# One compare of two spread operands in place of three compares with a value per partition, in the one-hot columns of a graph network kernel

## The edit

For each window the three compares that write `low_hot`, one for each chunk, each with one value per partition from `keys`, become one compare over all three chunks. It reads two tensors, both spread by a stride of zero: the 128 column numbers over the three chunks, and the three keys over 128 columns. The semaphore is raised by that one instruction. The compares of `cell_hot` stay as they are.

```diff
                     for t in range(WK):
                         dve.tensor_scalar(cell_hot[:, w % HB, t, :], cell_key[:, :], cell_of[:, q, w, t:t + 1], None,
                                           ALU.is_equal)
-                    for t in range(WK):
-                        last = dve.tensor_scalar(low_hot[:, w % HB, t, :], iota_b[:, :], keys[:, q, w, t, 2:3], None,
-                                                 ALU.is_equal)
-                    last.then_inc(cell_hots, 1)
+                    dve.tensor_tensor(low_hot[:, w % HB, :, :], over(iota_b[:, :], WK),
+                                      wide(keys[:, q, w, :, 2], P), ALU.is_equal).then_inc(cell_hots, 1)
```

## The computation

```
# layer 0: one message per edge, mean by destination
msg = relu(concat([x[src], edge_attr]) @ W_msg + b_msg)
summed = segment_sum(msg, dst)
h = concat([x, summed / max(counts, 1)]) @ W_upd + b_upd
x = x + relu(layernorm(h) * gamma + beta + x0)     # x0: the layer's input
# layer 1: two convolutions over the same edges, hidden width 16
h = x @ W1
out = segment_sum(h[src] * dinv[src] * dinv[dst], dst) + b
```

## Where the time went without the edit

| | before |
|---|---|
| median of 3 runs | 2310.44 us (2307.88 to 2313.64) |
| the profiled execution: time, span | 2308.15 us, 2306.6 us |
| TensorE matmul busy | 1943.5 us (84%) |
| VectorE busy | 1451.0 us (63%), 7084 instructions |
| ScalarE busy | 1041.7 us (45%) |
| GpSimd busy | 1535.3 us (67%), 1587 instructions |
| mean granted TensorE clock | 0.913 |
| gathers, first and last start | 52.9 us, 2053.5 us |

### Profiler output for the unedited kernel

The page is one execution under the profiler, slowest core; times in us unless marked ns, Lnnn a source line. Parts: engine busy times, 40 slices in busy tenths (PEclk is TensorE's granted clock), DMA queues, the critical chain, the costliest instruction groups (busy, mean ns, idle before and its releaser), DMA issues. The chain is left out here.

```text
span 2306.6 us, 62931 instructions
## 1 busy us (share of the span) xinstructions
PE 1943.5 (84%) x17426; PEld 1479.5 (64%) x17426; DVE 1451.0 (63%) x7084; ACT 1041.7 (45%) x2435; POOL 1535.3 (67%) x1587
## 2 busy tenths in 40 slices
PE   4599888998988887898988988889888989875787
PEld 3277666666666665676666666666666667654776
DVE  5577666666666666666666666667666666753322
ACT  4065554554544554554554454445554445540000
POOL 2677777777777777777777777777777777740000
PEclk8799999989999999989989899999999989987888
DMA  6344444444444444444444444444444444427866
GB/s 188 98 144 136 129 123 125 128 133 120 128 132 117 132 128 124 130 115 132 129 132 120 121 133 122 133 119 132 129 116 132 129 124 129 132 89 309 347 246 261
DMA packets 238831, 331.29 MB, mean 144 GB/s; under 512 B 157187, under 2 KB 170752, under 8 KB 238393
## 3 DMA queue, kind: packets, MB, share of 16 engines
q1 hardware_dynamic: 186178, 222.13, 30.9%
q0 software_dynamic: 51008, 105.73, 17.1%
q10 hardware_dynamic: 1332, 0.48, 0.1%
HBM read 280.02 MB, written 48.15 MB: 142 GB/s over the span
## 5 line engine op out<-in xcount | busy, mean ns | idle before, releaser
L392 POOL DMA_INDIRECT work<-y_table,src_rows x1563 | 1518.3, 971 | 528.1 <-issue 467.9
L562 DVE TENSOR_SCALAR cell_hot<-cell_key,cell_of 128x392 bf16<-128x392 f16 x2352 | 646.3, 329 | 61.0 <-issue 37.5
L877 PE MATMUL bank<-work,wu_cat 128*128 128x512 f32 (+1 forms) x782 | 474.7, 691 | 213.9 <-DMA work<-y_table,src_rows 213.3
L758 ACT ACTIVATE cells<-cell_banks 128x784 fp8e4<-128x784 f32 x392 | 322.7, 823 | 616.8 <-PE cell_banks L886 603.4
L869 PEld LDWEIGHTS bank<-wm_bot,work 128*128 128x128 f32 x3126 | 461.0, 212 | 212.4 <-issue 212.4
L886 PE MATMUL cell_banks<-cell_hot,low_hot 128*128 128x392 bf16 x2352 | 490.2, 346 | 36.7 <-DVE low_hot L565 36.0
L565 DVE TENSOR_SCALAR low_hot<-iota_b,keys 128x128 bf16<-128x128 bf16 x2352 | 488.5, 278 | 0.0
L869 PE MATMUL bank<-wm_bot,work 128*128 128x128 f32 x3126 | 460.8, 296 | 0.0
L899 PEld LDWEIGHTS bank<-hot,msgs 128*128 128x128 f32 x3126 | 406.8, 194 | 37.6 <-DVE aggT L576 8.7
L744 ACT ACTIVATE msgs<-bank 128x512 f32<-128x512 f32 x391 | 233.3, 597 | 409.1 <-PE bank L877 400.6
L899 PE MATMUL bank<-hot,msgs 128*128 128x48 f32 x3126 | 393.8, 269 | 1.6 <-DVE aggT L576 1.4
(11 more groups left out here) (150 smaller groups left out, 1363.2 us busy)
## 6 DMA issues: line engine op xcount, KB each, us to landing
work<-in_edges_T SPq DMA_DIRECT2D x196, 512.0 KB
adjacency<-cells SPq DMA_DIRECT2D x49, 784.0 KB
work<-y_table,src_rows POOLq DMA_INDIRECT x1563
work<-adjacency SPq DMA_DIRECT2D x7, 3136.0 KB, 12.7
aggT<-adjacency SPq DMA_DIRECT2D x7, 3136.0 KB, 12.0
hT<-adjacency SPq DMA_DIRECT2D x5, 3136.0 KB, 13.5
keys<-fields SPq DMA_DIRECT2D x784, 4.5 KB
y_table<-work SPq DMA_DIRECT2D x7, 448.0 KB, 6.2
```

The source lines that it names most:

```text
L392: pool.indirect_dma_start(gathered[n][:, t, :], None, y_table[:, :], bass.IndirectOffsetOnAxis(ap=src_rows[:, q, n * GT + t:n * GT + t + 1 ...
L562: dve.tensor_scalar(cell_hot[:, w % HB, t, :], cell_key[:, :], cell_of[:, q, w, t:t + 1], None, ALU.is_equal)
L758: act.activation(cells[:, q, :, 2 * p:2 * p + 2, :].rearrange("p a w d -> p w a d"), pair.rearrange("p w (a d) -> p w a d", d=SUB), ACT.Co ...
L877: pe.matmul(pm[n % 2][:, 0:c * D], ident, gathered[n][:, 0:c, :].rearrange("p t f -> p (t f)"), start=False, stop=True).then_inc(joined, 1)
```

## Timing with the edit

Run time went up by 1.9%.

The changed kernel takes 2355.53 us (2350.19 to 2357.24, 4 runs), against 2309.16 us for the kernel before (2306.97 to 2313.64, 4 runs). The ratio is 1.0194, with a 95% interval from 1.0171 to 1.0217: about 46 us slower. The forecast was 2388 us, between 2345 and 2425.

A forecast was written before the change was run, and what follows sets the result against it. The prediction took GpSimd's gathers in the edge loop to pace the kernel of 2307 us. Waits under the new compares, 87 us taken as 78, with little returned by the removed compares, gave 2388 us, between 2345 and 2425.

The forecast's parts named there:

- What sets the end: Edge loop: GpSimd's 1563 gathers at 1.27 us, about 1990 of 2307 us, pace the kernel; VectorE, 63% busy, is hidden.
- The compare's own length: VectorE, new compare: 384 elements at 0.96 ns each take about 0.53 us, about even with the three old ones' 0.57 us.
- The mechanism: GpSimd against VectorE: a two-operand compare holds a gather starting under it until it ends; seen excesses 0.45 and 0.20 us.
- The size of the hold: GpSimd gathers: 784 new compares, 0.42 of them catching a gather for 0.265 us on average, 87 us, taken as 78.
- What is given back: The three removed compares return little, since most gathers beside them take 0.94 us; no size given.
- The other way that the prediction named: Two-operand compares hold nothing, fewer VectorE instructions recover part of 42 us: about 2300 us; faster by over 0.3% got 0.07.

## Looking back

### Why the prediction was right in direction and too large

The main cause of the outcome: the gathers on GpSimd set the pace of this kernel, and a VectorE compare that reads two tensors from SBUF holds a gather that starts under it until some 0.42 us after the compare began. By an estimate from 1.04 ns an element that is about when its 384 elements have been read. The change added 784 such compares, one for each window. In the changed kernel 243 gathers were caught and took 251 ns more each, 61 us together; the 1563 gathers as a whole went from 1518.3 to 1568.9 us, and the time from 2309.16 to 2355.53 us.

- **What sets the end.** The prediction said that the gathers pace the loop and that VectorE's own time is hidden. Right: in seven kernels whose times range from 2281 to 2356 us, the profiled span less the gathers' busy time stayed between 784 and 788 us.
- **The compare's own length.** It was put at 0.53 us, from 192 elements in 341 ns and 48 in 203 ns. It measured 546 ns, and VectorE's busy time hardly moved, from 1451.0 to 1444.9 us. Right.
- **The mechanism.** From two slow gathers beside the compare of the edges, the prediction inferred that a two-operand compare holds a gather to its end. That it holds the gather was shown, not only argued. With a compare of one tensor operand in its place, as one instruction and longer (600 ns), the gathers that started under it took no more, and the kernel took 2281.26 us. With the two-operand compare cut into three, the wait of a caught gather fell from 251 to 83 ns, a third, and the kernel took 2339.38 us. That both tensors must lie in SBUF was not tested by a run; 12 gathers that started under a sum with one operand in PSUM (L628) took at most 3 ns more, which agrees and is no proof. "To its end" was not right: the hold ended 0.41 to 0.43 us after the new compare began, which lasts 0.546 us, and 0.20 us after the compare of the edges began, which lasts 0.35 us (median of 36 gathers with L523 next behind it). The two gathers that it was read from fitted by luck: with the instruction that stood behind the compare in the one case (L531) gathers are held to 0.40 us, in the other (L513) to 0.35 us, so each was held by two instructions in a row. The Trainium skill (SBUF — State Buffer, "Who interferes with whom") says that a VectorE instruction with two SBUF inputs contends with a GpSimd instruction that reads SBUF, and that the form of a compare that also writes out a sum does not; both agree with these numbers. The same section tells of a probe in which a two-tensor operation did not stall DMA issued from GpSimd; for the gathers here, which take their row numbers from SBUF, the measurement says otherwise: 1.29 us in place of 0.94.
- **The size of the hold.** The prediction counted 0.42 of 784 compares, 329 catches of 0.265 us, which is 87 us, and took 78. Measured were 243 catches of 0.251 us, 61 us: this term was 17 us too large. The wait was nearly right and the number of catches too high. 304 gathers started under a compare, not far from 329, but 61 of these started in its last 50 ns, when it no longer held a gather. Nor do gathers start at random against VectorE's work. They cluster: 135 start between 50 and 100 ns into a compare, and a single one between 100 and 250 ns. The trace shows why: a compare of 392 elements (315 ns, median) that runs while a gather ends is itself stretched, to over 375 ns in 299 cases, and in 297 of these it ends 75 to 95 ns after the gather's end. From there the instructions take fixed times to the next gather; 112 of the 135 gathers follow such a stretched compare.
- **What is given back.** The prediction took this as nothing, and this step failed: "the three compares that go return little". In the changed kernel the gathers that do not start under the new compare took 10 us less in all than in the kernel before, so that 61 us of holds made only 50.6 us of gather time. With one compare of one tensor in place of the three small ones the kernel took 2281 us against 2305 in the same comparison, 24 us less, and the gathers' busy time fell by 25.3 us. Measured against that kernel, the second operand costs 0.0299 of the time (1.0194 less 0.9895), 69 us of 2307, and 69 less 24 is the 45 us that the change cost. That 69 is near the 78 of the prediction is luck in part: its gather time is 76 us, of which 61 stand under the new compare and 15 under other instructions, which the prediction did not count.
- **Why the small compares cost time.** Gathers that start under the small compares take 1 ns more, which looked like proof that they cost nothing. Why they cost 24 us was not settled, but the traces show one way. A small compare that runs while a gather ends is stretched: 475 of 2352 lasted over 305 ns where the median is 245, and each of these ended within 110 ns after a gather's end. The 372 gathers next behind such a compare make 14 of the 42.8 us that the gathers of the kernel before take above 944 ns each; the one-tensor compares of 600 and 400 ns were never stretched, at most 611 and 413 ns. Letting the merged compare run at four elements a cycle, as the small ones do, brought back some 8 us in the gathers, with overlapping intervals for the time. In the trace before, the excess sits under the neighbours of the small compares: 17 us under the three compares of 392 elements, 12 us under the compare of the edges and 8 us under L640, a scaling of two tensors; with the one compare of 600 ns these are 7, 6 and 0 us. For L640 the reason can be seen: before, 19 gathers start in its first 100 ns and take 0.40 us more each; with the 600 ns compare three start there, in its first 40 ns, and take no more. So the small compares seem to shift where the gathers start, but no run isolated that.

The other way that the prediction named, some 2300 us because two-operand compares hold nothing, did not come about.

### What to carry to other kernels

Where GpSimd's indirect DMAs are back to back and set the pace, price each VectorE instruction by its SBUF tensor operands before its length: here three compares of one tensor and a value per partition were better than one of two tensors, though VectorE was busy as long with either. To merge small instructions, keep one tensor operand, and look for gathers that start under an instruction and last longer: two such pairs in a timeline gave the direction here. And gathers that start under an instruction and last no longer do not prove that it is free: taking it away moved the time by 24 us, which only a run could show.

### What the runs showed of the hardware

- A two-operand compare holds a gather at the gather's start. In the changed kernel those that started 50 to 100 ns into the two-operand compare took 345 ns more (median of 135), those 250 to 300 ns into it 115 ns more (median of 74); those that found VectorE idle 60 ns after their start took no more on average (552 of them).
- The wait ends before the instruction does, about when its elements have been read: 0.41 to 0.43 us after a compare of 384 elements began that lasts 0.546 us. Three compares of 128 elements held a gather 83 ns on average, one of 384 held it 251 ns.
- The hold works the other way for one-tensor compares at four elements a cycle. In the changed kernel those of 392 elements take 315 ns (median) and up to 561 ns, and of the 299 over 375 ns all but two ended 75 to 95 ns after the end of a gather. The two-tensor compares of 128 elements stayed between 270 and 292 ns.
- A compare of one tensor and a value per partition over 384 bf16 elements took 400 ns with the tensor spread by a stride of zero and 308 ns with it stored densely; if the 1.04 ns an element of the two-tensor compares (279 ns for 128 elements, 546 ns for 384) is one element a cycle, two a cycle take an estimated 200 ns and four 100 ns, and that difference of 100 ns is near the measured 92. With a running sum it took 600 ns, 200 ns over the first, as one element a cycle would (400 ns against 200, an estimate too). None of the three held a gather that started under it by more than 10 ns on average.
- The Trainium skill (VectorE: DVE Perf Modes, "The perf-mode tier table") puts one-tensor operations in bf16 at four elements a cycle. The dense operand agrees: 384 elements take 63 ns more than the 245 ns of 128, 0.25 ns an element. For the spread operand the run showed about half of that speed.
